# Layer norm statistics of attention's rounds: epsilon and first guess moved to GpSimd, the guess in one operation

## The chip, the cores and the metric

The kernel runs on one core of one Trainium2 chip. The metric is the device time of one execution in microseconds (us), lower is better. A core has five engines with queues of their own: TensorE (PE in the profile; its weight loads are PEld), VectorE (DVE), ScalarE (ACT), GpSimd (POOL) and SyncE (SP), which issues most of the transfers. They meet only in semaphores.

## The reference

A block of three sublayers on x of shape 8 x 256 x 256 in float32, each on a layer norm of its input without scale or shift:

```
def _layernorm(x, axis=-1, eps=1e-05):
    m = jnp.mean(x, axis=axis, keepdims=True)
    v = jnp.var(x, axis=axis, keepdims=True)
    return (x - m) / jnp.sqrt(v + eps)
...
    x = x + 0.5 * _L0_ffn_ref(_layernorm(x, axis=-1), ...)
    x = x + _L0_attn_ref(_layernorm(x, axis=-1), ...)
    x = x + 0.5 * _L0_ffn_ref(_layernorm(x, axis=-1), ...)
```

The feed-forward sublayer sends each token to one of 8 experts (256 to 512 to 256, SiLU gate), by the largest of 8 logits. Attention is causal, with 16 query heads of 16 elements in 4 groups that share a key and value head.

## The kernel before

The 2048 tokens lie in 16 tiles of 128, two to each of the 8 sequences ("batches"), with a token on each partition. The whole x stays in SBUF as the tile `xt`. There are three stages: the first feed-forward layer (up to about 128 us of the span), attention (to about 287 us) and the second feed-forward layer.

**Layer norm** is written out in small operations over columns, one column for each tile of tokens. `bn_stats` and `bn_aggr` give mean and variance in `mv`; epsilon is added into `ve`; a first guess of the inverse square root is taken from the bits of `ve` (read as an integer, shifted right by one bit into `hv`, and subtracted from a constant into `rs`); three Newton steps then refine `rs` with `nw` as their scratch tile. On GpSimd (`newton`) a step is four operations, on VectorE (`newton_dve`) three. Each operation waits for the one before it through the engine's own counter.

Outside attention's loop the three operations on `ve`, `hv` and `rs` stand in `ln_stats` (L415 to L418), which is called five times, always on VectorE: twice in the first stage and three times at the entry of attention.

**Attention** is a loop of 32 steps n, which are batch b = n // 4 and group g = n % 4, written out by hand on each engine; the order in the code is the order on the engine. TensorE computes scores twice: once in bf16 to find each row's maximum (`a_max_pe`, L1519 and L1523, seven steps ahead, in three chunks for each step, into two banks that take turns), and once to use them (`a_scores`, L1569). VectorE reduces each chunk to maxima (`a_max_dve`, L1535 and L1536) and frees its bank, and it divides and adds each step's output into `xt` (`a_heads_sum`, `a_heads_div`, `a_heads_add`: L1639, L1643, L1650). ScalarE takes the exponentials (L1579), GpSimd masks them (`a_mask`, L1588), and TensorE applies them to the values (`a_values`, L1601, L1604), which waits for the mask. `a_heads_pe` (L1630) transposes the output of the step before into a bank that VectorE must have emptied, so it waits for L1650. Each batch's queries and keys are projected (L1347, L1354) and split into three bf16 parts three batches ahead. VectorE does a part of that split (L1444, L1448), GpSimd another at g = 2 (`a_split_dve3`, L1452, L1454), and SyncE then issues twelve transfers (L1464, L1481) that stack the parts for `a_max_pe`.

**A round** is layer norm's work within the loop. In round b, at step 4b + 2, VectorE takes the statistics of the batch that attention finished (b - 1, for the second feed-forward layer) and finishes those of batch b + 5 (for attention itself). Its pieces lie between the other work of that step: `round_stats_done`, `round_aggr` (L518), `round_eps` (L522), then the two reductions of a chunk, `round_half` (L526), `round_guess` (L531). The last one increments `s_st[2]`. GpSimd's `round_newton` waits for that at step 4b + 3, behind the masks of step n + 1, and runs its twelve operations (L443 to L446). This holds for rounds 0 to 4. Round 5's Newton steps stand at n = 23 (two of them) and n = 24 (the third), and `route_scale` (L681) on VectorE at n = 25 waits for them; from there run the router's choice (L714 to L724), and TensorE's `first_ranks_pe` (L893), which waits for the choice. Round 6's statistics follow `route_scale` directly on VectorE, all in one piece (`round_stats`), and its Newton steps stand at n = 27, 28 and 29 on GpSimd. The last round (FINAL, 7) is wholly on VectorE, at the start of the second feed-forward layer.

```
                if g == 2 and b < B - 2:
                    round_aggr(b, seen)
...
                if g == 2 and b < B - 2:
                    round_eps(b, seen)
                for c in chunks(n, 2):
                    a_max_dve(c)
                if g == 2 and b < B - 2:
                    round_half(b, seen)
...
                if g == 2 and b < B - 2:
                    round_guess(b, seen)
```

Of the kernel before, what the change touches and what calls it, by code (L numbers as in the profile page):

```python
# [24 lines left out]
P = 128  # L25
# [134 lines left out]
def macaron(nc, x, wq, bq, wkv, bk, bv, router, wall, constf, constb, onerow,  # L160
            out):
    with ExitStack() as ctx:
# [29 lines left out]
        hv = sb("hv", [P, NT], I32)  # L192
# [214 lines left out]
        def ln_stats(k, i, seen):  # L407
# [3 lines left out]
            for t in range(t0, t1):  # L411
# [4 lines left out]
            link(nc.vector.tensor_scalar(hv[:, t0:t1], ve[:, t0:t1].bitcast(I32), 1, None,  # L416
                                         ALU.arith_shift_right), seen)
            nc.vector.tensor_scalar(rs[:, t0:t1], hv[:, t0:t1], -1.0, RSQRT_MAGIC,  # L418
# [96 lines left out]
        def round_aggr(b, seen):  # L515
            nc.vector.wait_ge(dve, seen[0])
            for t in round_tiles(b):
                mark(nc.vector.bn_aggr(mv[:, t, :], bn[:, t, :]), seen)  # L518

        def round_eps(b, seen):  # L520
            nc.vector.wait_ge(dve, seen[0])
            mark(nc.vector.tensor_scalar(of_round(ve[:], b), of_round(mv[:, :, 1], b), EPS, None, ALU.add), seen)  # L522

        def round_half(b, seen):
            nc.vector.wait_ge(dve, seen[0])
            mark(nc.vector.tensor_scalar(of_round(hv[:], b), of_round(ve[:].bitcast(I32), b), 1, None,  # L526
                                         ALU.arith_shift_right), seen)

        def round_guess(b, seen):
            nc.vector.wait_ge(dve, seen[0])  # L530
            nc.vector.tensor_scalar(of_round(rs[:], b), of_round(hv[:], b), -1.0, RSQRT_MAGIC,  # L531
                                    ALU.mult, ALU.add).then_inc(s_st[2], 1)

        def round_last(seen):

            round_stats(FINAL, seen)
            round_newton(FINAL, seen)

        def round_newton(b, seen, *part):
            eng, steps = (nc.vector, newton_dve) if b == FINAL else (nc.gpsimd, newton)  # L540
            eng.wait_ge(s_st[2], b + 1)
            steps(of_round(ve[:], b), of_round(rsf, b), of_round(nw[:], b), s_rs[2], seen, *part)

        def round_stats(b, seen):
# [3 lines left out]
            round_eps(b, seen)  # L548
            round_half(b, seen)
            round_guess(b, seen)  # L550
# [1403 lines left out]
        def _(v):  # L1954
# [62 lines left out]
            for n in range(NG * B):  # L2017
# [24 lines left out]
                if g == 2 and b < B - 2:  # L2042
                    round_eps(b, seen)
                for c in chunks(n, 2):
                    a_max_dve(c)
                if g == 2 and b < B - 2:
                    round_half(b, seen)
# [85 lines left out]
```

## Time and profile before

| | |
|---|---|
| time, median of 3 runs | 398.64 us (398.38 to 400.58) |
| span of the profiled execution, first to last instruction | 397.6 us |
| own time of the profiled execution | not given apart from its span |
| TensorE busy | 361.3 us, 91% |
| VectorE busy | 242.6 us, 61% |
| GpSimd busy | 169.8 us, 43% |
| ScalarE busy | 142.5 us, 36% |
| mean granted TensorE clock | 0.968 of full speed |
| chain that ended last, by engine | TensorE 68%, VectorE 20%, no other over 3% |

The span is one execution seen by the hardware profiler; the median is 1.0 us above it. Busy shares are means over three stages that differ: in a stage, what counts is which wait ends last on the engine that has the most work. Lines such as L522 are lines of the kernel before. An operation's duration in the trace holds everything from its start to its end, also time in which it is held up once started.

### The profile page before, as it was taken

How to read it: one execution, taken by the hardware profiler on the slowest of the kernel's cores; microseconds unless marked ns; L12 is line 12 of the kernel's file. 1: busy time of each engine (PE TensorE's matmuls, PEld its weight loads, DVE VectorE, ACT ScalarE, POOL GpSimd, SP SyncE). 2: the span in 40 equal slices, each digit the busy share in tenths (PEclk: the TensorE clock that was granted, in tenths of full speed). 3: DMA queues.
4: the chain of work that ended last, by engine and by line, in shares of the span. 5: the costliest groups of instructions: out<-in, count | busy, mean ns of one | idle time of the engine just before them, and what ended most of it. 6: DMA issues, size and time to landing. Idle time of an engine off the chain costs nothing.

```text
span 397.6 us, 8485 instructions
## 1 busy us (share of the span) xinstructions
PE 361.3 (91%) x3149; PEld 293.3 (74%) x3149; DVE 242.6 (61%) x773; ACT 142.5 (36%) x300; POOL 169.8 (43%) x291
## 2 busy tenths in 40 slices
PE   8679999999999778898999999899899999999980
PEld 4439999999967346576676666676599999999670
DVE  4887864222332766887989779789847874332220
ACT  2312111111120334675676757576434111111110
POOL 2040333565213243467767655565802424663111
PEclk9879999999999998999999999998989999999995
DMA  8959871249701644423616154100210111399100
GB/s 260 411 192 329 298 252 54 67 150 343 275 25 48 199 116 83 87 54 64 106 25 128 53 77 83 50 27 29 85 37 27 41 41 46 95 357 350 37 17 21
DMA packets 28099, 50.07 MB, mean 126 GB/s; under 512 B 4812, under 2 KB 21584, under 8 KB 27026
## 3 DMA queue, kind: packets, MB, share of 16 engines
q1 hardware_dynamic: 20082, 24.89, 22.7%
q0 software_dynamic: 4592, 21.76, 15.8%
q10 hardware_dynamic: 3376, 2.80, 2.4%
q8 instruction: 27, 0.44, 0.5%
q14 instruction: 22, 0.18, 0.2%
HBM read 34.95 MB, written 6.82 MB: 105 GB/s over the span
## 4 chain that ended last, share of the span: by engine, by line
PE 68%; DVE 20%; issue 3%; DMA 2%; SPq 2%; ACT 2%; ACTq 1%; POOL 1%; POOLq 0%; DVEq 0%
PE bank L1104 27%; PE bank L1130 14%; DVE mxa L1536 4%; PE bank L1347 4%; PE bank L577 3%; PE bank L1569 3%; PE bank L1519 3%; PE bank L1601 2%; PE bank L1094 2%; PE bank L1066 2%; PE bank L1630 2%; DVE area L1650 1%; SPq L1464 1%; DMA area<-x 1%; PE bank L1126 1%
## 5 line engine op out<-in xcount | busy, mean ns | idle before, releaser
L1104 PEld LDWEIGHTS bank<-area,W 128*128 128x128 f32 x1024 | 120.3, 194 | 4.0 <-ACT area L1207 2.5
L1104 PE MATMUL bank<-area,W 128*128 128x128 f32 x1024 | 121.2, 277 | 2.0 <-ACT area L1207 2.0
L1284 DVE TENSOR_TENSOR area<-area,bank 128x512 f32<-128x512 f32 x34 | 23.3, 687 | 68.8 <-issue 46.1
L1130 PE MATMUL bank<-W,area 128*128 128x256 f32 x256 | 60.9, 381 | 0.2 <-DVE area L1269 0.2
L1579 ACT ACTIVATE area<-bank 128x512 f32<-128x512 f32 x96 | 52.6, 597 | 19.0 <-PE bank L1569 18.8
L1588 POOL TENSOR_SCALAR_AFFINE_SELECT area<-area 128x512 f32<-128x512 f32 x64 | 40.6, 641 | 39.0 <-ACT area L1579 38.9
L1536 DVE TENSOR_REDUCE mxa<-bank 128x2 f32<-128x512 f32 (+2 forms) x96 | 51.8, 545 | 8.1 <-PE bank L1523 8.0
L1218 ACT ACTIVATE area<-bank 128x512 f32<-128x512 f32 x34 | 20.3, 597 | 97.9 <-PE bank L1104 91.4
L1130 PEld LDWEIGHTS bank<-W,area 128*128 128x128 f32 x256 | 46.1, 190 | 6.2 <-issue 1.2
L952 POOL DMA_INDIRECT out<-area,sidx x17 | 17.0, 1002 | 59.0 <-DVE area L1269 56.8
L952 POOL DMA_INDIRECT x2d<-area,sidx x17 | 16.9, 996 | 59.1 <-DVE area L1269 55.3
L1519 PE MATMUL bank<-area 96*128 96x192 bf16 (+3 forms) x256 | 34.0, 236 | 3.5 <-DVE mxa L1536 2.3
L1569 PE MATMUL bank<-area 97*128 97x256 bf16 x192 | 35.6, 276 | 0.0
L1269 DVE SCALAR_TENSOR_TENSOR area<-bank,ms,area 128x256 f32<-128x256 f32 x34 | 16.4, 481 | 27.9 <-PE bank L1130 25.5
L1207 ACT COPY area<-bank 128x256 f32<-128x256 f32 x34 | 12.6, 372 | 47.8 <-PE bank L1066 47.8
L1519 PEld LDWEIGHTS bank<-area 96*128 96x128 bf16 x256 | 17.3, 98 | 14.4 <-DVE mxa L1536 5.6
L940 POOL DMA_INDIRECT area<-x,gidx x18 | 17.6, 976 | 15.4 <-DVE sidx L766 10.3
L1523 PE MATMUL bank<-cb 128*128 128x128 bf16 (+1 forms) x96 | 23.1, 240 | 0.0
L585 ACT COPY area<-bank 128x512 f32<-128x512 f32 x16 | 9.4, 585 | 35.7 <-PE bank L577 35.7
L940 POOL DMA_INDIRECT area<-rows,gidx x18 | 18.2, 1010 | 7.1 <-issue 5.0
L577 PE MATMUL bank<-cf,area 128*128 128x128 f32 x96 | 17.5, 312 | 3.8 <-DVE area L562 3.1
L1601 PE MATMUL bank<-area,V 128*32 128x256 f32 x256 | 20.9, 398 | 0.0
(209 smaller groups left out, 540.0 us busy)
## 6 DMA issues: line engine op xcount, KB each, us to landing
W<-wall SPq DMA_DIRECT2D x24, 512.0 KB, 6.5
area<-area SPq DMA_DIRECT2D x42, 128.0 KB, 3.8
area<-x SPq DMA_DIRECT2D x8, 256.0 KB, 5.7
area<-x2d SPq DMA_DIRECT2D x8, 256.0 KB, 4.5
rows<-area ACTq DMA_DIRECT2D x8, 256.0 KB, 2.8
area<-JV SPq DMA_DIRECT2D x40, 32.0 KB, 3.5
area<-area SPq DMA_DIRECT2D x12, 64.0 KB, 2.7
area<-x,gidx POOLq DMA_INDIRECT x18, 2.8
```

Of the source, the lines that this page charges most:

```text
L577: last = nc.tensor.transpose(o[:, c, i * P:(i + 1) * P], src[:, i, c * P:(c + 1) * P], ident)
L940: nc.gpsimd.indirect_dma_start(dst, None, table, bass.IndirectOffsetOnAxis(ap=gidx[:, bass.ds(j, 1)], axis=0)).then_inc(done, 16)
L952: nc.gpsimd.indirect_dma_start(ffn_out[l], bass.IndirectOffsetOnAxis(ap=sidx[:, bass.ds(t, 1)], axis=0), ob[:, j % OB, :], None, bounds_ch ...
L1104: last = pe.matmul(ps[:, i * P:(i + 1) * P], W[:, w:w + P], xT[:, j % 2, c, :], start=(c == 0), stop=(c == C - 1))
L1130: last = pe.matmul(y, hT[:, n % 2, i, :], W[:, bass.ds(off + at, H)] if mixed(n) else W[:, off + at:off + at + H], start=(i == 0), stop=(i ...
L1284: v.tensor_tensor(out, sil[:, n % 2, :], bank[2 + n % 2][:], ALU.mult).then_inc(f_h[l], 1)
L1519: pe.matmul(o[:, 2 * P * h + at:2 * P * h + at + w], Qs[0:KROWS, r, 2 * g + h, i, :], Ks[0:KROWS, r, g, 0:w], start=(h == 0 and at == 0), ...
L1536: v.tensor_reduce(out[:, :, 3 - u], o[:, :, 0:(4 - u) * QW], AX.X, ALU.max).then_inc(a_am, 1)
L1569: last = pe.matmul(o, Ks[0:KROWS + 1, r, g, k0:k0 + P], Qs[0:KROWS + 1, r, 2 * g + h, i0:i0 + 2].rearrange("p i (m q) -> p i m q", m=2), s ...
L1579: a.activation(PT[:, n % 2, u * 512:(u + 1) * 512], bank[u][:], ACT.Exp, scale=D ** -0.5).then_inc(a_e, 1)
L1588: p.affine_select(out=src, in_=src, compare_op=ALU.is_ge, fill=0.0, base=0, pattern=[[0, HG], [1, P]], channel_multiplier=-1).then_inc(a_p ...
L1601: pe.matmul(bank[5][32 * h:32 * h + 32, c0:c0 + S].rearrange("p (u q) -> p u q", u=2), V[:, b % VB, 0, g, :], early[:, h], start=True, sto ...
```

## The change

Three edits. In `ln_stats` and everywhere else the guess is one operation that multiplies the bits of `ve`, read as an integer, by -0.5 and adds the constant, in place of a shift and a second operation; `hv` goes. In rounds 0 to 6, epsilon and guess leave VectorE and are done by GpSimd, in front of the first Newton step; VectorE's last operation of such a round is `bn_aggr`, which increments `s_st[2]`, and GpSimd waits for a count of them. In the last round both stay on VectorE.

```diff
@@ ln_stats
             link(nc.vector.tensor_scalar(ve[:, t0:t1], mv[:, t0:t1, 1], EPS, None, ALU.add), seen)
-            link(nc.vector.tensor_scalar(hv[:, t0:t1], ve[:, t0:t1].bitcast(I32), 1, None,
-                                         ALU.arith_shift_right), seen)
-            nc.vector.tensor_scalar(rs[:, t0:t1], hv[:, t0:t1], -1.0, RSQRT_MAGIC,
+            nc.vector.tensor_scalar(rs[:, t0:t1], ve[:, t0:t1].bitcast(I32), -0.5, RSQRT_MAGIC,
                                     ALU.mult, ALU.add).then_inc(s_st[k], 1)
@@ rounds
             for t in round_tiles(b):
-                mark(nc.vector.bn_aggr(mv[:, t, :], bn[:, t, :]), seen)
-
-        def round_eps(b, seen):
...
-        def round_half(b, seen):
...
-        def round_guess(b, seen):
...
+                last = nc.vector.bn_aggr(mv[:, t, :], bn[:, t, :])
+                last.then_inc(s_st[2], 1)
+
+        def aggregated(b):
+
+            return sum(len(round_tiles(i)) for i in (*range(B - 1), FINAL) if i <= b)
+
+        def round_guess(b, eng, count, seen):
+
+            eng.wait_ge(s_st[2], aggregated(b))
+            v = of_round(ve[:], b)
+            eng.tensor_scalar(v, of_round(mv[:, :, 1], b), EPS, None, ALU.add).then_inc(count, 1)
+            seen[0] += 1
+            eng.wait_ge(count, seen[0])
+            eng.tensor_scalar(of_round(rs[:], b), of_round(ve[:].bitcast(I32), b), -0.5, RSQRT_MAGIC,
+                              ALU.mult, ALU.add).then_inc(count, 1)
+            seen[0] += 1
+            eng.wait_ge(count, seen[0])
...
+        def round_newton(b, seen, steps=range(3)):
+
+            if 0 in steps:
+                round_guess(b, nc.gpsimd, pool, seen)
+            newton(of_round(ve[:], b), of_round(rsf, b), of_round(nw[:], b), s_rs[2], seen, steps)
@@ the loop on VectorE
-                if g == 2 and b < B - 2:
-                    round_eps(b, seen)
                 for c in chunks(n, 2):
                     a_max_dve(c)
-                if g == 2 and b < B - 2:
-                    round_half(b, seen)
```

The order on each engine shows what moves. VectorE in round 1, from the aggregation to the addition into `xt` that TensorE waits for, before:

```order
L518 BN_AGGR mv<-bn 128x2 x4
L522 TENSOR_SCALAR ve<-mv 128x2x2
L1535 TENSOR_REDUCE mxa<-bank 128x2
L1536 TENSOR_REDUCE mxa<-bank 128x2
L526 TENSOR_SCALAR hv<-ve 128x2x2
L531 TENSOR_SCALAR rs<-hv 128x2x2
L1639 RECIPROCAL rc<-bank 128x8
L1536 TENSOR_REDUCE mxa<-bank 128x2
L1643 TENSOR_TENSOR at<-bank,rc 128x128
L1650 TENSOR_TENSOR area<-area,at 128x2x64
```

and with the change (its lines are numbered one to three lower there):

```order
L515 BN_AGGR mv<-bn 128x2 x4
L1534 TENSOR_REDUCE mxa<-bank 128x2
L1535 TENSOR_REDUCE mxa<-bank 128x2
L1638 RECIPROCAL rc<-bank 128x8
L1535 TENSOR_REDUCE mxa<-bank 128x2
L1642 TENSOR_TENSOR at<-bank,rc 128x128
L1649 TENSOR_TENSOR area<-area,at 128x2x64
```

Three operations of VectorE are gone from in front of the chunk's reductions and the addition.

GpSimd around n = 23, round 5, where two Newton steps stand between the masks, before (`area` is the masked tile `PT`):

```order
L1588 AFFINE_SELECT area<-area 128x512 x8
L443 TENSOR_TENSOR nw<-rs 128x2
L444 TENSOR_TENSOR nw<-nw,ve 128x2
L445 TENSOR_SCALAR nw<-nw 128x2
L446 TENSOR_TENSOR rs<-rs,nw 128x2
```

and with the change:

```order
L1587 AFFINE_SELECT area<-area 128x512 x8
L526 TENSOR_SCALAR ve<-mv 128x2
L529 TENSOR_SCALAR rs<-ve 128x2
L440 TENSOR_TENSOR nw<-rs 128x2
L441 TENSOR_TENSOR nw<-nw,ve 128x2
```

Two operations of GpSimd stand in front of the first step, and so in front of the next masks.

## Rows read from the trace of the kernel before

**Rows 1.** Timeline of PE, round 1: start, us, operation, [idle before <- releaser]

```profile
195.33 0.34 PE L1519 MATMUL bank<-area 96*128 96x192 bf16 x2 [0.16 <-DVE mxa L1536]
...
197.57 0.41 PE L1630 MATMUL bank<-cf,OT 128*128 128x128 f32 x2 [0.43 <-DVE area L1650]
```

**Rows 2.** Timeline of DVE, round 1

```profile
193.89 0.85 DVE L522 TENSOR_SCALAR ve<-mv 128x4 f32<-128x4 f32 x1
...
195.19 0.20 DVE L526 TENSOR_SCALAR hv<-ve 128x4 int32<-128x4 int32 x1
195.42 0.54 DVE L531 TENSOR_SCALAR rs<-hv 128x4 int32<-128x4 int32 x1
...
196.86 0.57 DVE L1650 TENSOR_TENSOR area<-area,at 128x128 f32<-128x128 f32 x1
```

**Rows 3.** Timeline of POOL, round 1

```profile
193.57 1.15 POOL L1452 TENSOR_TENSOR area<-area 128x512 bf16<-128x512 f32 x1
...
195.30 0.64 POOL L1588 TENSOR_SCALAR_AFFINE_SELECT area<-area 128x512 f32<-128x512 f32 x1
```

**Rows 4.** Timeline of DVE, round 5, with GpSimd idle

```profile
259.55 0.17 DVE L522 TENSOR_SCALAR ve<-mv 128x2 f32<-128x2 f32 x1
```

**Rows 5.** Timeline of PE, round 0

```profile
179.82 0.34 PE L1519 MATMUL bank<-area 96*128 96x128 bf16 x4 [0.65 <-DVE mxa L1536]
...
180.59 0.41 PE L1630 MATMUL bank<-cf,OT 128*128 128x128 f32 x2 [0.32 <-DVE area L1650]
```

**Rows 6.** Timeline of PE: a batch's first chunks, rounds 2 and 5

```profile
203.97 0.38 PE L1519 MATMUL bank<-area 96*128 96x256 bf16 x2
...
253.95 0.39 PE L1519 MATMUL bank<-area 96*128 96x256 bf16 x2 [1.19 <-DMA area<-JV]
```

**Rows 7.** Timeline of SP's queue: the last transfer of round 1's stack

```profile
198.97 0.60 SPq L1481 DMA_DIRECT2D area<-JV  x1
```

**Rows 8.** Chain that ended last: start, us, what; round 4's last transfer

```profile
251.39 2.52 DMA area<-JV
```

**Rows 9.** The same chain, at two calls of ln_stats

```profile
25.32 0.18 DVE hv L416
...
130.23 0.18 DVE hv L416
```

**Rows 10.** Timeline of POOL: round 5's first Newton step and the masks behind two

```profile
262.75 0.19 POOL L443 TENSOR_TENSOR nw<-rs 128x2 f32<-128x2 f32 x1
...
265.00 1.22 POOL L1588 TENSOR_SCALAR_AFFINE_SELECT area<-area 128x512 f32<-128x512 f32 x2
```

**Rows 11.** Timeline of DVE, from route_scale through round 6

```profile
267.44 0.57 DVE L681 TENSOR_TENSOR sg<-lg,rs 128x80 f32<-128x80 f32 x1 [0.31 <-POOL rs L446]
...
268.99 0.53 DVE L522 TENSOR_SCALAR ve<-mv 128x2 f32<-128x2 f32 x1
269.56 0.17 DVE L526 TENSOR_SCALAR hv<-ve 128x2 int32<-128x2 int32 x1
269.76 0.17 DVE L531 TENSOR_SCALAR rs<-hv 128x2 int32<-128x2 int32 x1
```

**Rows 12.** Timeline of PE, late in the attention loop

```profile
266.52 0.64 PE L1601 MATMUL bank<-area,V 128*32 128x256 f32 x8
...
273.11 0.41 PE L893 MATMUL bank<-oh,cb 128*128 128x8 bf16 x10 [0.72 <-DVE oh L724]
```

**Rows 13.** Timeline of POOL, masks behind the Newton steps of round 2

```profile
217.51 1.22 POOL L1588 TENSOR_SCALAR_AFFINE_SELECT area<-area 128x512 f32<-128x512 f32 x2
```

**Rows 14.** Timeline of PE, the operation that waits for those masks

```profile
222.74 0.64 PE L1601 MATMUL bank<-area,V 128*32 128x256 f32 x8
```

**Rows 15.** Windows: us, busy of PE, PEld, DVE, ACT, POOL, then PEclk, DMA, GB/s

```profile
273.00:276.00 3.00, 2.89 (x32) 2.03 (x36) 2.76 (x12) 1.09 (x3) 1.07 (x5) 0.57 0.00 0
```

**Rows 16.** Timeline of PE, six matmuls of scores behind the wait and later

```profile
274.23 1.49 PE L1569 MATMUL bank<-area 97*128 97x256 bf16 x6
...
277.25 0.82 PE L1569 MATMUL bank<-area 97*128 97x256 bf16 x6
```

More of the change, by code:

```diff
@@ L191, in macaron @@
         ve = sb("ve", [P, NT])
-        hv = sb("hv", [P, NT], I32)
         rs = sb("rs", [P, NT], I32)
@@ L517, in round_aggr @@
             for t in round_tiles(b):
-                mark(nc.vector.bn_aggr(mv[:, t, :], bn[:, t, :]), seen)
-        def round_eps(b, seen):
-            nc.vector.wait_ge(dve, seen[0])
-            mark(nc.vector.tensor_scalar(of_round(ve[:], b), of_round(mv[:, :, 1], b), EPS, None, ALU.add), seen)
-        def round_half(b, seen):
-            nc.vector.wait_ge(dve, seen[0])
-            mark(nc.vector.tensor_scalar(of_round(hv[:], b), of_round(ve[:].bitcast(I32), b), 1, None,
-                                         ALU.arith_shift_right), seen)
-        def round_guess(b, seen):
-            nc.vector.wait_ge(dve, seen[0])
-            nc.vector.tensor_scalar(of_round(rs[:], b), of_round(hv[:], b), -1.0, RSQRT_MAGIC,
-                                    ALU.mult, ALU.add).then_inc(s_st[2], 1)
+                last = nc.vector.bn_aggr(mv[:, t, :], bn[:, t, :])
[12 more added lines that the diff above has]
+            eng.wait_ge(count, seen[0])
         def round_last(seen):
             round_stats(FINAL, seen)
[L537 to L542, printed above, removed]
+            round_guess(FINAL, nc.vector, dve, seen)
+            newton_dve(of_round(ve[:], FINAL), of_round(rsf, FINAL), of_round(nw[:], FINAL), s_rs[2], seen)
+        def round_newton(b, seen, steps=range(3)):
+            if 0 in steps:
+                round_guess(b, nc.gpsimd, pool, seen)
+            newton(of_round(ve[:], b), of_round(rsf, b), of_round(nw[:], b), s_rs[2], seen, steps)
         def round_stats(b, seen):
@@ L547, in round_stats @@
             round_aggr(b, seen)
-            round_eps(b, seen)
-            round_half(b, seen)
-            round_guess(b, seen)
         def ln_apply(b, eng=nc.vector, which=range(TB)):
@@ L2041, in _ @@
                     a_neg_copy(b + 1)
-                if g == 2 and b < B - 2:
-                    round_eps(b, seen)
                 for c in chunks(n, 2):
                     a_max_dve(c)
-                if g == 2 and b < B - 2:
-                    round_half(b, seen)
                 if g == 0 and b + 1 < B:
@@ L2051, in _ @@
                     round_stats_next(b, seen)
-                if g == 2 and b < B - 2:
-                    round_guess(b, seen)
                 if n == LATE:
```

## The prediction, as it was put on record

> **What bounds the kernel now.** The chain that ended last is read first: TensorE holds 68% of it and VectorE 20% (table above). The two feed-forward stages are TensorE's matmuls back to back, and the change does nothing inside them. VectorE's share lies in two places: the short serial stretches in front of a stage, and the attention loop. In the loop, the timeline of TensorE shows what VectorE costs it in a round. In round 1 TensorE stands idle twice: 0.16 us for a bank of the maxima, and 0.43 us for the addition L1650 [rows 1]. Rounds 2, 3 and 4 show the same two waits within 0.01 us. Only these waits can be won; everything else that VectorE does there is beside TensorE's work, although the chain runs through VectorE for some 10 us of each round.
>
> The timeline of VectorE shows why it is late. The three operations that go, or move, last 0.85, 0.20 and 0.54 us for 4 columns [rows 2]. The same kind lasts 0.17 us in round 5, where GpSimd is idle [rows 4]. The rest is time spent held: L522 ends at 194.74, and GpSimd's L1452 ended at 194.72; L531 ends at 195.96, and GpSimd's mask ended at 195.94 [rows 2, 3]. So such an operation of VectorE, started while one of GpSimd runs, stays until that one is over. The Trainium skill's "GPSIMD Engine Reference" (Key points) names the cause: shared SBUF interfaces, contended by VectorE's two-port modes and its operations with two SBUF inputs.
>
> **The change, part by part.** Durations are from one execution with a span of 397.6 us. The median of the runs is 398.64, 1.0 above; the trace has no own time for that execution, so the differences are taken off 398.64.
>
> *The guess in one operation in ln_stats.* Five calls lose one operation of 0.18 us with 0.02 us behind it [rows 9]. Two of them stand on the chain: in front of the first expert tile, and where VectorE normalises the first batch of attention while TensorE has only warming matmuls. Gain 2 x 0.20 = 0.4 us. The first call is covered by TensorE's transposes and logits (VectorE waits for them anyway), the other two by the projections for batches 0 and 1, which VectorE waits for afterwards. The one operation that goes in the last round runs beside an expert tile's matmuls: nothing.
>
> *Rounds 1 to 3.* VectorE loses 0.85 us in front of the chunk of three-quarter width's bank, and in all 0.85 + 0.13 + 0.54 + 0.04 between operations = 1.56 us in front of L1650 (the 0.13 is L526 less its overlap with the reduction before). The first wait is 0.16 us and needs 0.16. The second: L1650 ends 0.59 + 0.02 us too late in all, and has 1.56 us to come forward. Part of that is given back: the reduction in front of it needs a chunk from TensorE, and L1650 itself reads two SBUF operands, so it can be held up in turn by the mask of 195.30 to 195.94 [rows 3]. Even released at 195.94 it ends at about 196.3, and TensorE, 0.16 early, wants it at about 197.0. So both waits go: 0.59 us for each of three rounds, 1.8 us. TensorE is then limited by its own order.
>
> *Round 0.* The same with other numbers: 0.65 and 0.32 us of wait [rows 5], 0.97 us gained.
>
> *Round 4.* It has the same 0.58 us of waits, but they win nothing. One step into round 5 TensorE waits 1.19 us for a transfer [rows 6] whose stack SyncE began to issue before this round's statistics, as soon as TensorE had finished the scores that used its place; the last one lands at 251.39 + 2.52 = 253.91 [rows 8]. The transfer moves with TensorE's earlier work, so the gains of rounds 0 to 3 pass through and this one only lengthens the wait.
>
> *GpSimd.* It gains two operations in each of seven rounds. Eight operations of Newton and their waits take 265.00 - 262.75 = 2.25 us, so one costs 0.28 us [rows 10] and two 0.56. No row shows an integer input on GpSimd. On VectorE the integer form costs as much as the float one (0.17 and 0.17, [rows 11]), so I take 0.28 for both; the bounds are 0.19 (an operation without its wait, [rows 10]) and 1.15 us (the longest single elementwise operation in this loop, on 512 elements, [rows 3]). In rounds 0 to 4 nothing waits for it: the masks behind Newton end at 218.73 and the matmuls that need them start at 222.74 [rows 13, 14], 4.0 us of cover, 3.4 once TensorE is 0.59 faster. Without it each such round would lose what is over. VectorE's work has no wait on Newton there; the normalisation that follows it is GpSimd's own, with a step or more of room. SP's and ACT's queues are not touched. In round 6 the two operations fall at n = 27 into time in which GpSimd waits for exponentials.
>
> *Round 5 and 6, the end of the loop.* Here GpSimd is on the path. Two Newton operations more at n = 23 push the masks at 265.00 by 0.56, and the matmuls at 266.52 that need the second one by about 0.3 [rows 10, 12]. They also push `route_scale`, which already waits 0.31 us for GpSimd, by 0.56 [rows 11]. Behind it VectorE loses round 6's three operations, 0.53 + 0.17 + 0.17 and 0.06 between = 0.93 us [rows 11]. So the router's choice is there 0.93 - 0.56 = 0.37 us earlier, and TensorE, which waited 0.72 us for it [rows 12], is ready for it at about the same time (0.72 less the 0.3 lost). Gain 0.4 us.
>
> **The sum:** 0.4 + 1.8 + 0.97 + 0.37 = 3.5 us, **395.1 us**. With the bounds for GpSimd's two operations (0.38 to 2.3 us in place of 0.56) the last term is +0.55 to -1.4: 394.9 to 396.9.
>
> The Trainium skill speaks against such a move. "GPSIMD Engine Reference" (Engine selection) sends elementwise work to VectorE and calls GpSimd about twice as slow with two inputs, near line rate with one. The rows give 0.28 against 0.20 us for such an operation with its wait, 1.4 times. With twice VectorE's 0.20, two would take 0.80, and the sum would be 3.3 us in place of 3.5.
>
> **The rivals.**
>
> *The holding moves to other operations.* VectorE's next operation with two SBUF operands takes over the waits, and only the unheld cost of the three, 3 x 0.17 = 0.5 us, is won in each round. For it: L1650 lasts 0.57 us in round 1 for 128 elements, less than the 0.85 for four, but more than the unheld 0.17 [rows 2, 4]. Against it: the reductions in between read PSUM and show no holding. Four rounds give 4 x 0.5 = 2.0 instead of 2.8: 395.9 us. By the rule of "GPSIMD Engine Reference" (Key points) cited above this is what would happen, since L1650 has two SBUF inputs.
>
> *Transfers become the bound.* If the stack for batch b + 3 arrived just in time, a faster round would end in that wait. Round 1's last transfer is issued at 198.97 and by round 4's row takes 2.52 us to land, 201.5; TensorE wants it at 203.97 [rows 6 to 8]. That is 2.5 us of room, of which 0.6 is used in each round and won back by the next, since the issues start with TensorE's scores. If it bound all the same from round 1, 0.4 + 0.97 + 0.37 = 1.8 is left: 396.9 us.
>
> *TensorE's clock comes out ahead.* Behind the 0.72 us wait the granted clock was 0.57 for 3 us, which is the 1.2 GHz level for most of them [rows 15]; the six matmuls of scores took 1.49 us there and 0.82 later [rows 16]. With the wait gone the fall may go too. It cost 0.67 there and about 0.6 on the value matmuls and others: 395.1 - 1.3 = 393.8. Against it: the clock fell in other stretches without such a wait directly before, and not behind the 1.19 us wait [rows 6].
>
> *The clock falls once more.* Round 4's wait grows to 1.19 + 0.58 = 1.8 us. A fall behind it costs some 1.3 us as above: 396.4.
>
> *Slower: the integer guess is slow on GpSimd.* If the two new operations took X us in place of 0.56, the end of the loop is late one for one, and from X = 3.4 each of rounds 0 to 3 (and the masks behind them) loses X - 3.4. The time is 398.64 - (0.4 + 2.8 + 0.93 - X) + 4 (X - 3.4). It is above the time before from X = 3.6 and above 400.6 from X = 4. At 4.2 it is 401.9. For it: no row has this form on GpSimd. Against it: twelve float forms of the same size took 0.19 each, and it would need some twenty times that.
>
> **How the numbers follow.** A measurement of this kernel can tell about 0.5%, 2.0 us, from no change: faster is under 396.6, slower over 400.6. Chances: forecast 0.49; holding moves 0.14; clock ahead 0.12; transfers bind 0.12; clock falls once more 0.09; slow on GpSimd 0.04. Below 396.6 lie the forecast, its neighbours at 395.9 and 393.8, and most of 396.4: 0.78. Within 0.5% lie the transfers and the rest: 0.18. Slower 0.04. The range runs from 393.3, the clock's case of 393.8 with half a microsecond for the other executions' spread, to 397.3, the transfers' case and GpSimd's upper bound (both 396.9) without the 0.4 us of ln_stats; the slow case is left out.
>
> **What would show it.** In the profile after, L1519 and L1630 of rounds 1 to 3 have no idle time before them that VectorE ended, a round is 16.4 us in place of 17.0, and VectorE has no small operation of over 0.3 us there. L1650 should still come before TensorE wants it. GpSimd's new operations take 0.2 us each. The wait for the transfer in round 5 grows to about 1.8 us. L893 starts 3.5 us earlier. Wrong would be: a wait of L1630 for L1650 that stays, an idle TensorE in front of L1601 for a mask in rounds 1 to 4, or `route_scale` later against the end of its exponentials by more than 0.6 us.

## The result, and the profile after

| | before | with the change |
|---|---|---|
| time, median of 20 runs each | 399.24 us (396.93 to 403.15) | 397.83 us (396.70 to 399.55) |
| ratio, 95% interval | | 0.9965 (0.9950 to 0.9979) |
| own time of the profiled execution | not given apart from its span | 397.72 us |
| span of it | 397.6 us | 396.0 us |
| TensorE busy | 361.3 us, 91% | 357.7 us, 90% |
| VectorE busy | 242.6 us, 61% | 233.6 us, 59% |
| GpSimd busy | 169.8 us, 43% | 173.9 us, 44% |
| chain: TensorE, VectorE, transfers | 68%, 20%, under 3% | 65%, 13%, 7% |

The change is worth 0.2% to 0.5%, 0.8 to 2.0 us. The forecast was 395.1 with a range from 393.3 to 397.3; 397.83 lies outside it. The kernel before itself came out at 399.24, 0.6 us above the 398.64 that the forecast was taken off; so it forecast a gain of 3.5 us, and 1.4 was measured.

To see where the time went I lay the two traces side by side at TensorE's value matmuls, the first operation of each step n (L1601 before, L1600 after). The **lead** is the time by which a kernel starts step n earlier than the kernel before; what it gains between two steps is the change of its lead. Each figure compares one profiled execution with one.

| stretch | lead gained, us | forecast |
|---|---|---|
| n = 0 to 4 (round 0) | 1.22 | 0.97 |
| n = 4 to 8 (round 1) | -0.02 | 0.59 |
| n = 8 to 12 (round 2) | 0.77 | 0.59 |
| n = 12 to 16 (round 3) | 0.75 | 0.59 |
| n = 16 to 20 (round 4) | 0.95 | 0.58 |
| n = 20 to 22 (wait for the stack, and behind it) | -2.85 | -0.58 |
| n = 24 to 28, 28 to 31 | 1.04, -1.42 | together 0.37 |
| n = 0 to 31 | 0.44 | 3.1 |

Rounds 0 to 3 gave together 2.72 us; the forecast had 2.77 (with 3 x 0.59 taken as 1.8). In round 2 neither wait of [rows 1] is there, as the timeline of TensorE after shows:

```profile
209.66 0.33 PE L1518 MATMUL bank<-area 96*128 96x192 bf16 x2
...
211.28 0.38 PE L1629 MATMUL bank<-cf,OT 128*128 128x128 f32 x2
```

In round 3 a wait of 0.15 us for the addition is left. A round now takes 16.2 us (rounds 2 and 3), where the forecast had 16.4; round 1 still takes 17.0. GpSimd does its new operations in 0.23 and 0.20 us, the integer form no slower than the others (timeline of GpSimd after, round 2, 4 columns):

```profile
211.69 0.23 POOL L526 TENSOR_SCALAR ve<-mv 128x4 f32<-128x4 f32 x1
212.01 0.20 POOL L529 TENSOR_SCALAR rs<-ve 128x4 int32<-128x4 int32 x1
```

The lead of 4.81 us at n = 20 (1.14 of it brought from ahead of attention) then meets the stack of batch 7. SyncE begins to issue it at 239.03, 3.86 us earlier than before (242.89), but TensorE arrives 4.8 us earlier. The queue of SyncE after, its first and last row, and then TensorE's wait:

```profile
239.03 1.85 SPq L1463 DMA_DIRECT2D area<-area  x3
...
247.81 0.60 SPq L1480 DMA_DIRECT2D area<-JV  x1
```

```profile
250.43 0.39 PE L1518 MATMUL bank<-area 96*128 96x256 bf16 x2 [2.48 <-DMA area<-JV]
```

The wait was 1.19 [rows 6]. Of the 1.3 us, 0.95 is round 4's own gain, which the forecast gave up; 0.3 is the transfers taking 11.35 us from the first row to the last landing (250.38) in place of 11.02 (242.89 to 253.91). Then the granted clock, which was 1.00 there before, falls for some 3.4 us. Windows of the kernel after (columns as in [rows 15]):

```profile
244.00:248.00 4.00, 3.90 (x42) 2.40 (x41) 3.33 (x11) 1.97 (x6) 2.85 (x16) 1.00 0.37 84
248.00:252.00 4.00, 1.57 (x10) 1.08 (x10) 1.05 (x3) 1.18 (x2) 1.71 (x3) 0.85 0.16 41
252.00:256.00 4.00, 4.00 (x41) 2.93 (x40) 2.38 (x9) 2.06 (x4) 1.19 (x2) 0.73 0.01 2
```

That is the 1.2 GHz level for most of a stretch in which TensorE had full work; it costs 1.5 us (lead 3.5 once the wait is paid, 1.96 at n = 22).

Two smaller losses. In round 1 TensorE waits again, in other places than before, so that 0.46 us is lost by n = 6 and won back by n = 8 (timeline of TensorE after):

```profile
188.89 0.66 PE L576 MATMUL bank<-cf,area 128*128 128x128 f32 x4 [0.33 <-DVE mT L1554]
191.66 0.41 PE L1629 MATMUL bank<-cf,OT 128*128 128x128 f32 x2 [0.45 <-DVE area L1649]
```

At the end of the loop GpSimd is late for the masks of n = 25 by 0.24 us and for those of n = 29 by 1.18. The profile names no releaser for the second ("issue"); that it is the masks is read from the times, since TensorE starts 0.21 us behind their end here and 0.21 or 0.22 behind it in four of the runs below. Of the 1.18 us, 0.57 is not the move's: every run below that has round 6 on VectorE waits 0.57 us there. The rest is the two operations, and one of Newton's that is held for 1.00 us while VectorE runs a product of bf16 tiles that the round's shift in time has put beside it. Timelines after of TensorE, GpSimd and VectorE:

```profile
264.97 0.64 PE L1600 MATMUL bank<-area,V 128*32 128x256 f32 x8 [0.24 <-POOL area L1587]
...
275.70 0.64 PE L1600 MATMUL bank<-area,V 128*32 128x256 f32 x8 [1.18 <-issue]
```

```profile
272.86 1.00 POOL L442 TENSOR_SCALAR nw<-nw 128x2 f32<-128x2 f32 x1
273.95 0.20 POOL L443 TENSOR_TENSOR rs<-rs,nw 128x2 f32<-128x2 f32 x1
274.22 1.27 POOL L1587 TENSOR_SCALAR_AFFINE_SELECT area<-area 128x512 f32<-128x512 f32 x2
```

```profile
272.74 1.07 DVE L737 TENSOR_TENSOR JV<-oh,vals 128x880 bf16<-128x880 bf16 x1
```

Of what lies ahead of attention nothing is shown as a gain: n = 0 is 1.14 us earlier in this profile, and 0.33 us later in a second execution of the same kernel (below). The difference is there before any instruction that the change touches. Four transposes of the first tiles, before:

```profile
8.33 1.12 PE L577 MATMUL bank<-cf,area 128*128 128x128 f32 x4
```

and in the profiled execution after:

```profile
7.91 0.66 PE L576 MATMUL bank<-cf,area 128*128 128x128 f32 x4
```

Such transposes take over 0.9 us up to about 10 us in the first, and only up to about 5 us in the second. The two durations are in about the ratio of those at the two levels of the clock in [rows 16]. But the profile's clock column reads 1.00 for both executions in that stretch, so that TensorE's clock rose later in one is likely and not shown.

### The profile page after: what moved, and what is told of

Its sections match the earlier page's. It is cut to its first block, busy times and chain, and to the rows that moved or that the text cites. A ratio compares the mean times of both kernels' runs of the same rounds, so it can differ in the third digit from the quotient of the medians.

```text
span 396.0 us, 8468 instructions
## 1 busy us (share of the span) xinstructions
PE 357.7 (90%) x3145; PEld 291.5 (74%) x3149; DVE 233.6 (59%) x746; ACT 142.7 (36%) x300; POOL 173.9 (44%) x305
## 4 chain that ended last, share of the span: by engine, by line
PE 65%; DVE 13%; DMA 7%; issue 6%; SPq 3%; POOL 2%; ACT 1%; ACTq 1%; POOLq 0%; DVEq 0%
PE bank L1103 26%; PE bank L1129 13%; PE bank L1518 4%; PE bank L1346 3%; PE bank L1568 3%; DVE mxa L1535 2%; PE bank L1600 2%; DMA area<-x2d 2%; PE bank L1065 2%; PE bank L1093 2%; PE bank L576 2%; DMA area<-x 2%; PE bank L1629 1%; DMA x2d<-area,sidx 1%; PE bank L658 1%
## 5 line engine op out<-in xcount | busy, mean ns | idle before, releaser
L1268 DVE SCALAR_TENSOR_TENSOR area<-bank,ms,area 128x256 f32<-128x256 f32 x34 | 16.4, 481 | 27.7 <-PE bank L1129 25.2
L1600 PE MATMUL bank<-area,V 128*32 128x256 f32 x256 | 20.9, 398 | 1.4 <-issue 1.2
L576 PE MATMUL bank<-cf,area 128*128 128x128 f32 x96 | 16.7, 301 | 4.2 <-DVE area L561 3.2
```

Source lines behind the costliest of these rows:

```text
L576: last = nc.tensor.transpose(o[:, c, i * P:(i + 1) * P], src[:, i, c * P:(c + 1) * P], ident)
L1600: pe.matmul(bank[5][32 * h:32 * h + 32, c0:c0 + S].rearrange("p (u q) -> p u q", u=2), V[:, b % VB, 0, g, :], early[:, h], start=True, sto ...
```

## The experiments

Each ran beside the kernel before on the same chip. "n = 0 to 31" and the like are leads gained, from one profiled execution each; where a kernel was run twice they agree within 0.1 us (the changed kernel 0.44 and 0.44, round 0 on VectorE 2.74 and 2.83). The kernel before was profiled once without an edit, but its run with warm matmuls, the same up to n = 20, stays within 0.02 us of it until there. Medians scatter more: single times of one kernel lie up to 6.2 us apart. The ratio is to the kernel before, with its interval; several of these intervals overlap, and such runs are not told apart by time.

| run | 0 to 16 | 0 to 24 | 24 to 31 | 0 to 31 | median, us | ratio (95%) |
|---|---|---|---|---|---|---|
| changed, again | 2.74 | 0.79 | -0.35 | 0.44 | 397.95 | 0.9944 (0.9921 to 0.9968) |
| one operation only | 2.57 | 0.78 | -0.47 | 0.31 | 398.40 | 0.9954 (0.9926 to 0.9983) |
| warm in the wait | 2.74 | 2.40 | -0.35 | 2.05 | 397.08 | 0.9950 (0.9918 to 0.9981) |
| rows written later | 2.75 | 1.32 | -0.34 | 0.98 | 397.02 | 0.9937 (0.9908 to 0.9965) |
| move, two operations | 2.95 | 1.06 | -0.57 | 0.49 | 397.67 | 0.9949 (0.9918 to 0.9980) |
| round 0 on VectorE | 3.49 | 3.13 | -0.39 | 2.74 | 396.16 | 0.9911 (0.9877 to 0.9944) |
| the same again | 3.51 | 3.18 | -0.35 | 2.83 | 396.72 | 0.9919 (0.9892 to 0.9947) |
| before, with warm | -0.02 | -0.82 | -0.51 | -1.33 | 400.74 | 1.0007 (0.9974 to 1.0039) |
| all mended | 3.50 | 3.64 | -0.89 | 2.75 | 395.58 | 0.9884 (0.9843 to 0.9924) |
| rounds 0 and 5 on VectorE | 3.46 | 1.61 | 0.26 | 1.87 | 396.22 | 0.9890 (0.9863 to 0.9918) |
| 0 and 5, warm, rows | 3.48 | 3.64 | 0.26 | 3.90 | 394.60 | 0.9867 (0.9848 to 0.9886) |
| one operation, warm, rows | 2.48 | 2.31 | -0.48 | 1.83 | 397.18 | 0.9918 (0.9893 to 0.9944) |

The kernel before had medians of 400.17, 399.93 and 399.92 in the three groups.

**The changed kernel again** (no edit).

> The changed kernel once more, as the yardstick for the other runs on this chip. Theory A (the loop's rounds win about 3.7 us, and the wait for the last batch's transfers, the clock's fall behind it and GpSimd's later masks take back about 3.2): ratio 0.996 to 0.998 to the kernel before, TensorE idle 2 to 3 us in front of batch 7's first chunk, granted clock 0.5 for some 3.4 us behind it, matmuls of the values at step 16 some 2.7 us further ahead of the kernel before than at step 0. Theory B (the rounds won little, and what shows in the first trace is one execution's start): those matmuls no further ahead at step 16 than at step 0 by more than 1 us.

Same leads, same wait (2.49 us), same fall of the clock (0.63 from 252 to 256), and 1.16 us at n = 29. Only the start differs: the first expert matmul starts at 28.54 us against 27.37. The first transposes here are the long ones of the kernel before, up to past 9.5 us.

**One operation only**: the kernel before with the shorter guess, all of it still on VectorE.

```diff
-            mark(nc.vector.tensor_scalar(of_round(hv[:], b), of_round(ve[:].bitcast(I32), b), 1, None,
-                                         ALU.arith_shift_right), seen)
-            nc.vector.tensor_scalar(of_round(rs[:], b), of_round(hv[:], b), -1.0, RSQRT_MAGIC,
+            nc.vector.tensor_scalar(of_round(rs[:], b), of_round(ve[:].bitcast(I32), b), -0.5, RSQRT_MAGIC,
                                     ALU.mult, ALU.add).then_inc(s_st[2], 1)
```

> Only the guess in one operation, everywhere; in the rounds epsilon and guess stay on VectorE. Theory A: each round loses only the short shift, 0.13 to 0.20 us on VectorE's way to L1650, so at most 0.2 us for each of rounds 0 to 3, and 0.4 us in front of the stages; by step 16 some 0.6 to 0.9 us more than at step 0, most of it lost again in the transfer wait: ratio 0.998 to 1.000. Theory B' (the holding of the third operation depends on when it starts, and starting 0.2 us earlier only lengthens it): nothing in the rounds at all, 0.4 us in all, ratio 0.999 to 1.000.

Both theories missed: at most 0.2 us for each round was said, or nothing. It gains 2.57 us to n = 16, nearly as much as the whole change: 1.23 in round 0 and 0.44 to 0.46 in each of rounds 1 to 3. The ratio, 0.9954, is likewise lower than the 0.998 to 1.000 of both. Timeline of VectorE, round 1:

```profile
192.92 0.86 DVE L520 TENSOR_SCALAR ve<-mv 128x4 f32<-128x4 f32 x1
...
194.23 0.20 DVE L529 TENSOR_SCALAR rs<-ve 128x4 int32<-128x4 int32 x1
...
195.32 0.29 DVE L1647 TENSOR_TENSOR area<-area,at 128x128 f32<-128x128 f32 x1
```

Epsilon is held as long as before (0.86). The guess comes 0.2 us sooner, at 194.23, ahead of GpSimd's mask, which starts at 194.34; before, it started 0.12 us behind the mask [rows 2, 3]. So it takes 0.20 in place of 0.54, and the addition behind it is no longer held either (0.29, was 0.57). One 0.2 us operation gone thus removes 0.82 us of VectorE's time (0.20 + 0.34 + 0.28), and with it the 0.43 us wait of [rows 1]; the 0.16 us wait stays.

**Move with two operations**: the changed kernel, but the guess in two, the half as a multiplication by 0.5 that GpSimd can do.

```diff
+            eng.tensor_scalar(of_round(hv[:], b), of_round(ve[:].bitcast(I32), b), 0.5, None,
+                              ALU.mult).then_inc(count, 1)
...
-            eng.tensor_scalar(of_round(rs[:], b), of_round(ve[:].bitcast(I32), b), -0.5, RSQRT_MAGIC,
+            eng.tensor_scalar(of_round(rs[:], b), of_round(hv[:], b), -1.0, RSQRT_MAGIC,
```

> The move without the one-operation guess: GpSimd takes epsilon, half and guess in rounds 0 to 6 (the shift as a multiplication by 0.5, so that GpSimd can do it; 0.2 to 0.28 us), the layer norms outside the rounds take two operations as before. Lead over the kernel before of TensorE's value matmuls, gained from n = 0 to n = 16. Theory A (VectorE's three operations leave the rounds with all that was held; what GpSimd gets is covered): 2.6 to 2.8, as in the changed kernel (2.74), of it 0.75 in each of rounds 2 and 3; round 1 may lose 0.1 to 0.3 more than the 0.46 there, since GpSimd's masks come one operation later. Rival (it is the shorter guess that wins, as in the run with one operation only, 2.57): at most 1.3. At the tail the value matmuls of n = 29 wait 0.2 to 0.3 longer than 1.17 by theory A. Time 397.5 to 398.5 by theory A, 399 or more by the rival.

2.95 us, more than theory A's 2.6 to 2.8; the rival's 1.3 is out. Rounds 2 and 3 give 0.76 and 0.75 as in the changed kernel. Either half of the change alone therefore wins nearly everything up to n = 16: they remove the same holding. GpSimd's third operation costs nothing in the rounds, and round 1 loses less than with two (0.23 at the most, not 0.46, and at n = 8 it is 0.2 ahead): the loss there is no steady price of GpSimd's length, but hangs on what meets what. At the tail the waits for masks grew: 1.40 us at n = 29, 0.2 more than in the changed kernel, as theory A had it, and 1.00 at n = 25 in place of 0.24, which it had not; n = 24 to 27 took 8.61 us against 8.20.

**Round 0 on VectorE**: the changed kernel, but round 0's epsilon and one-operation guess stay where they were.

```diff
+ON_DVE = (0,)
...
+                if g == 2 and b < B - 2 and b in ON_DVE:
+                    dve_eps(b, seen)
                 for c in chunks(n, 2):
                     a_max_dve(c)
+                if g == 2 and b < B - 2 and b in ON_DVE:
+                    dve_guess(b, seen)
```

> The changed kernel, but round 0 has epsilon and the one-operation guess on VectorE. Theory A: the 0.46 us that the changed kernel loses at n = 6 comes from round 0's two added operations on GpSimd, which push the masks of n = 4 and 5 beside VectorE's L1649 (0.68 instead of 0.29). Then the waits at n = 6 (0.28 to 0.33 before the running maximum's transposes, 0.4 before the output's) are gone, round 0 still wins 1.2, and the lead gained from n = 0 to n = 16 is 3.1 to 3.3 instead of 2.74, with n = 8 at 1.65 instead of 1.23. Rival (the loss comes of TensorE's earlier start in round 1 whoever computes the guess): 2.7. Of what is won before n = 20 the transfer wait ahead of n = 21 takes all, so the lead gained to n = 24 is 0.6 to 0.9, and the time is within 0.5 us of the changed kernel's by either theory.

Theory A holds, and by more than it asked: 3.49 to n = 16, and n = 8 at 1.98. Timelines of VectorE (the addition of n = 5) and GpSimd (the masks beside it) in the changed kernel:

```profile
186.13 0.73 DVE L1649 TENSOR_TENSOR area<-area,at 128x128 f32<-128x128 f32 x1
```

```profile
186.08 0.64 POOL L1587 TENSOR_SCALAR_AFFINE_SELECT area<-area 128x512 f32<-128x512 f32 x1
```

and with round 0 on VectorE:

```profile
185.60 0.28 DVE L1661 TENSOR_TENSOR area<-area,at 128x128 f32<-128x128 f32 x1
```

```profile
184.99 0.64 POOL L1599 TENSOR_SCALAR_AFFINE_SELECT area<-area 128x512 f32<-128x512 f32 x1
```

So GpSimd's two operations of round 0 push its queue (masks and L561's normalisation) until a mask lies on VectorE's addition. Of TensorE's two waits in round 1 the first, 0.33 us, is gone without them, and the second is 0.15 in place of 0.45. The part of the expectation on the transfer failed: it said that the stack's wait would take all of it, 0.6 to 0.9 at n = 24, and 3.13 was kept. The wait is as long (2.50 us), since the issue moves with TensorE; but the clock did not fall behind it, which is 1.6 us of the difference to the changed kernel's 0.79.

**The same again**, for the clock.

> A repeat of the run with round 0 on VectorE, for the clock: there the wait for the stack was 2.50 us and the clock did not fall behind it, while it fell in the changed kernel twice behind 2.48 and 2.49. Theory A (nothing in the order of the work differs at n = 21; whether the clock falls depends on when the wait comes, not on the kernel): n = 0 to n = 16 again 3.5; the fall may come or not, and the lead at n = 31 is 2.7 without it and 1.1 to 1.2 with it. Rival (the kernel itself keeps the clock there): no fall, 2.7.

Again no fall behind a wait of 2.47 us, 2.83 at n = 31. The next run, whose instructions are the same up to n = 22, did fall. Windows from 248 to 256 us of this run and of that one:

```profile
248.00:252.00 4.00, 1.53 (x15) 1.00 (x13) 0.74 (x2) 0.91 (x2) 2.14 (x5) 1.00 0.20 50
252.00:256.00 4.00, 4.00 (x61) 2.96 (x61) 3.88 (x14) 3.09 (x7) 1.46 (x3) 1.00 0.03 6
```

```profile
248.00:252.00 4.00, 2.18 (x27) 1.38 (x27) 1.65 (x5) 1.14 (x3) 1.47 (x3) 0.90 0.12 33
252.00:256.00 4.00, 4.00 (x39) 3.13 (x39) 2.56 (x9) 1.97 (x4) 0.95 (x2) 0.68 0.03 6
```

So nothing in the order of the work up to the wait decides it. The expectation's theory, that it hangs on when the wait comes, was not tested further; the cause is open. Of eight profiled executions with a wait of 1.97 to 2.50 us there, the clock fell in six and not in two; behind 1.19 us (the kernel before) and in the five in which warm matmuls fill the wait it never did.

**Rounds 0 and 5 on VectorE.** The edit is `ON_DVE = (0, B - 3)`.

> The changed kernel, with rounds 0 and 5 on VectorE (one-operation guess), 1 to 4 and 6 on GpSimd. From n = 24 to n = 27 every run with round 5 on GpSimd took 8.2 us (waits of 0.4 for the maxima and 0.24 for a mask), every one with it on VectorE 7.6 (but 8.0 with all mended); from n = 27 to n = 31 those with round 6 on GpSimd 11.1 to 11.3, those on VectorE 12.0. Theory A (each round's loss is its own): 3.5 gained from n = 0 to n = 16, 3.1 at n = 24, then 7.6 and 11.3, so 3.3 to 3.5 gained at n = 31, against 2.74 with round 0 alone on VectorE, if the clock does not fall at n = 21; 1.6 less where it does. Rival (the tail's waits only change place): 2.5 to 2.8 without a fall.

With the fall, 1.87 at n = 31; theory A had 3.3 to 3.5, less 1.6, so 1.7 to 1.9. The stretch from n = 24 to 27 took 7.60 and from 27 to 31 11.27, both as it said: the mask at n = 25 is in time once GpSimd is rid of round 5's two operations, and the gain stays.

**Warm in the wait**: the changed kernel with ten matmuls that compute nothing ahead of the wait at n = 21.

```diff
                     a_scores(n + 1, 0)
+                if n == NG * (B - 3) + 1:
+                    warm(10, bank[6])
```

> The changed kernel with ten warming matmuls (2.2 us) put into TensorE's wait for batch 7's transfers, so that it works there in place of standing idle. Theory A: the wait itself stays as long (the transfers land when they did), but the granted clock stays at 1.00 behind it; the matmuls of the values at steps 21 to 24 are 1.5 us earlier than in the changed kernel, and 1.0 to 1.5 us of that reach the end: 0.996 or less of the changed kernel's time. Theory B (the stretch behind is set by VectorE or GpSimd anyhow, and the end of the loop swallows it): within 0.4 us of the changed kernel.

They leave 0.33 us of the 2.49, and the clock stays up. The lead at n = 24 is 1.6 us above that of the changed kernel, and it is kept to n = 31. Whether it reaches the end is not shown: by the medians the time is 0.998 of the changed kernel's (397.08 to 397.95), where 0.996 or less was expected, and the two ratios to the kernel before, 0.9950 and 0.9944, are the same within their intervals. In this profile the stretch from n = 31 to the end took 116.0 us against 114.5 and 114.7 in the two of the changed kernel: at the start of the second feed-forward stage the granted clock was low for 6.8 us (0.50 from 282 to 288 us) instead of 3.4. Timeline of TensorE in this run, and windows:

```profile
247.26 2.32 PE L874 MATMUL bank<-cb 128*128 128x512 bf16 x10
249.91 0.39 PE L1518 MATMUL bank<-area 96*128 96x256 bf16 x2 [0.33 <-DMA area<-JV]
```

```profile
248.00:252.00 4.00, 3.67 (x40) 1.99 (x39) 1.56 (x5) 1.22 (x4) 1.38 (x3) 1.00 0.15 38
252.00:256.00 4.00, 4.00 (x53) 3.25 (x50) 3.90 (x16) 3.04 (x7) 1.67 (x3) 1.00 0.22 69
```

**The kernel before with warm.** The same edit.

> The kernel before, with the ten matmuls of the run with a warm wait at n = 21. In the kernel before the wait for the stack is 1.19 us and no fall of the clock follows it. Theory A (the matmuls win by keeping the clock, not by themselves): the lead over the kernel before gained from n = 0 to n = 24 is within 0.2 of zero and the time is within 0.5 us of the kernel before's (the fall at 273 may shift). Rival (the matmuls speed up something else): 1 us or more gained, as the changed kernel gained 1.6 by them.

A miss in size: I had not set the ten matmuls' 2.3 us against a wait of 1.19. They end after the stack has landed, and L1519 starts at 254.73 in place of 253.95: 0.77 us lost. That they gain nothing by themselves holds. The run shows something else. It keeps the clock at 273 too, where the kernel before is slow [rows 15], and gains 1.0 us from n = 27 to 28 by it; by n = 30 it has lost 1.5 again. The kernel before with its fall takes 11.54 us from n = 27 to 31, this one without it 12.04. So the fall there cost nothing. With the clock up TensorE stands idle four times that the kernel before does not: 0.57 us at n = 29, 0.56 and 0.36 for `R` and 0.26 for `area` of VectorE. And VectorE's addition at n = 28 takes 0.75 us in place of 0.29, since it now starts beside a mask.

**Rows written later**: batch 3's rows go out at n = 21, not at n = 18, to leave the transfer engines to the stack.

```diff
-                    write_rows(a, b - 1)
+                    if b != B - 4:
+                        write_rows(a, b - 1)
+                if n == NG * (B - 3) + 1:
+                    write_rows(a, B - 5)
```

> The changed kernel with ScalarE's write of batch 3's finished rows (256 KB) moved from step 18 to step 21, out of the time in which the transfers of batch 7's stack run. Theory A1 (the transfers for batch 7 share the DMA engines with that write, which is why SyncE's issue stalls there for 1.5 to 2 us): the last transfer lands 1 to 2 us earlier, the wait shrinks from 2.5 to about 1 us, the clock may stay up, total 1 to 3 us faster than the changed kernel. Theory A2 (the stall has another cause, the stack's own transfers): landing within 0.3 us of the changed kernel relative to its first issue, same time.

The last transfer lands 10.85 us after the first issue instead of 11.35, and the wait is 1.97 instead of 2.49. That lies between A1 (1 to 2 us) and A2 (under 0.3): half a microsecond of the wait was that write. One issue of the stack is still held up for 1.86 us (2.06 in the changed kernel), so that has another cause, which stays open. The clock fell all the same (1.32 at n = 24).

**All mended**: rounds 0, 5 and 6 on VectorE, warm matmuls, later rows.

> The changed kernel with rounds 0, 5 and 6 on VectorE (one-operation guess), the ten matmuls in the wait at n = 21, and batch 3's rows written at n = 21 instead of n = 18. Theory A adds up: 3.2 gained from n = 0 to n = 16, 4.1 to n = 20, then 0.7 to 0.9 given back to the transfer, no fall of the clock, so 3.3 to 3.5 at n = 24 (warm alone 2.39, rows alone 1.32); after it no wait for a mask at n = 25 (0.24) and a wait at n = 29 of 0.6 or less instead of 1.17, so 3.0 to 3.6 at n = 31 (warm alone 2.05). Its span would be about 1 us below the run with the warm wait (395.4) if it starts attention as early: 394 to 395; time 395.5 to 396.5. Rival (the tail is bound elsewhere, by the rounds' router and transfers): no more than 2.4 at n = 31, time 397 as with the warm wait alone.

3.50 and 3.64 are somewhat above the 3.2 and the 3.3 to 3.5 expected, but 2.75 at n = 31 is below the 3.0 to 3.6: n = 24 to 27 took 8.0 us, although round 5 is on VectorE (7.6 in the other such runs), with a wait of 0.37 us at n = 27 for the transfer of the transposed maxima, and n = 27 to 31 took 12.01. Every run with round 6 on VectorE took 12.0 there with the clock up, every one with it on GpSimd 11.1 to 11.3, waits for the masks included. So round 6 gains about 0.75 us by the move.

**Rounds 0 and 5, warm, rows**: `ON_DVE = (0, B - 3)` and the two edits above.

> The same with the ten matmuls in the wait at n = 21 and batch 3's rows written at n = 21. Theory A: 3.5 gained at n = 16, 3.6 at n = 24 (as with all mended), and 3.7 to 3.9 at n = 31; the fastest of all, 395.0 to 395.6. Rival (later rows or warm matmuls cost at the tail what they win before it, as all mended suggests with 8.0 from n = 24 to n = 27 and 0.37 of wait for the transposed maxima at n = 27): 3.3 or less at n = 31, no better than the run before this one.

3.90 us at n = 31, the upper end of theory A, and 394.60 us: faster than before by 1.3% (1.1% to 1.5%), and than the changed kernel, whose intervals to the kernel before (0.9950 to 0.9979, 0.9921 to 0.9968) lie clear of this one's. Against rounds 0 and 5 on VectorE without the two edits the intervals overlap.

**One operation, warm, rows**: the kernel before with the shorter guess and the same two edits.

> All on VectorE with the one-operation guess, with the ten matmuls and the later rows: what is left to the move itself. Theory A: 2.57 gained from n = 0 to n = 16 as in the run with one operation only, against 3.5 with rounds 1 to 4 on GpSimd; the transfer wait is smaller by what is gained less, so 2.4 to 2.8 at n = 24, and 12.0 from n = 27 to n = 31, so 1.8 to 2.4 at n = 31. Rival (the transfer bounds, so that the move is worth nothing once the clock is kept): within 0.2 us of the lead of the run with rounds 0 and 5 on VectorE, warm and rows.

2.31 at n = 24 is just under theory A's 2.4, 1.83 at n = 31 within it. Against the run before this, the move of rounds 1 to 4 and 6 is worth 3.90 - 1.83 = 2.1 us once nothing takes it back, and the ratios, 0.9867 and 0.9918, say the same with intervals that just miss each other; in the change as it was made it was worth 0.44 - 0.31 = 0.1 in the loop.

## Why the prediction was wrong

In the loop 3.1 us were forecast and 0.44 measured. Of the 2.7 us that are missing, 1.6 is a fall of the clock behind the stack's wait, which the sum put at nothing; 0.75 is the end of the loop, mostly round 5's two operations on GpSimd (0.6); 0.3 is a longer issue of the stack. The rounds before that came out as summed, though not each by itself. In detail:

- **Rounds 0 to 3** held as a sum (2.72 for 2.77). Round 0 and rounds 2 and 3 each gave 0.2 us more than their rows of waits; round 1 gave nothing. The step that failed in round 1 is that GpSimd's two operations "are covered, since the masks behind Newton have 4.0 us before TensorE needs them". They are covered against TensorE (no wait for a mask in rounds 1 to 4), but not against VectorE: what they push lands beside other operations of VectorE and holds those. So L1629 waited for L1649 in round 1, which the prediction had named as a sign of being wrong. Round 0 on VectorE shows the cause, with 0.75 us more to n = 16.
- **That the three operations must leave VectorE** to end the holding of the guess and the addition was wrong. It was a matter of when they start: without the 0.2 us shift, the guess slips in ahead of the mask. Epsilon stays held, and the 0.16 us wait stays with it.
- **"The gains of rounds 0 to 3 pass through" the transfer**: nearly. 0.3 us was lost to a longer issue, and round 4's own gain (0.95 rather than 0.58) was given up as forecast. The wait reached 2.48 us instead of 1.8.
- **The clock falls once more behind it**: a rival at 0.09, priced 1.3 us; it cost 1.5 to 1.6. Warm in the wait gives it back in the loop, and the same matmuls gain nothing in the kernel before, where no fall is to be avoided. That shows the cause of the loss; why the clock falls behind such a wait in one execution and not in another stays open, and no run has a wait between 1.19 and 1.97 us, so what 1.8 would have done is not known. It should have had a larger chance: the chain of steps that lengthens a wait with every microsecond won was in the forecast itself. This is the largest single error.
- **The clock comes out ahead at 273.5**, priced at 1.3 us: it did, with the 0.72 us wait gone, and gained nothing, as the kernel before with warm shows.
- **The end of the loop**: forecast 0.37, measured -0.38 from n = 24. Round 5's two operations on GpSimd cost 0.6 us (8.2 against 7.6 from n = 24 to 27), not a shift of 0.3 that the router's own wait absorbs. The router's matmuls L892 start 2.0 us earlier than before, not 3.5. Round 6's move gains 0.75 against VectorE with the same clock, but the kernel before was not at that level: its slow clock had it at 11.54. The term read a stretch that the clock had bent.
- **GpSimd's price** was right: 0.23 and 0.20 us for the new operations, the bounds up to 1.15 unneeded. The Trainium skill's "GPSIMD Engine Reference" (Engine selection) puts only operations with two inputs at about twice VectorE's, and those with one near line rate. The two new operations have one input, and the trace agrees: 0.20 to 0.23 us on GpSimd, 0.17 to 0.20 on VectorE when nobody holds them. So the prediction's 0.80 for both by that page was not what the page says of them. The rival by its Key points (other two-input operations are held next) did happen, but mainly in round 1, which lost its 0.6 us by it, and at the end of the loop. That rule names two inputs or a two-port mode; the three operations that were held in the kernel before have one input each, and no run shows in which mode they ran.
- **ln_stats**, 0.4 us: not shown. From the first expert matmul to n = 0 the kernel before took 138.97 us, the changed kernel 139.21 and 139.51. Five of the fourteen profiled executions have the long transposes up to past 9 us (see above), and their first expert matmul starts at 28.35 to 28.75 us; in the nine others it is 27.22 to 27.63. All three kernels with two operations in `ln_stats` are among the five, but so are two with one, the changed kernel again and rounds 0 and 5 with warm and rows. Among the five, those two start it 0.2 us earlier on average, which is what the call in front of it was to give; two executions against three do not show it.
- **The median** moved by more than the loop: 1.4 us, and 2.2 in the group of its second run, against 0.44. Part of it may be how often the start is the slow one; single profiled executions can't show that, and it stays open.
- **A slip in the chances**: forecast, holding and clock ahead make 0.75, so the 0.78 below 396.6 holds a third of the case at 396.4, and not "most" of it.

## What to carry to other kernels

Before costing a small operation of VectorE at its busy time, look at what GpSimd runs beside it: starting 0.2 us earlier can be worth 0.8, and work moved to an idle GpSimd pushes that engine's queue onto someone else's operations. When a gain runs into a transfer, ask not only whether the wait grows but what TensorE's clock does behind it. A few matmuls that compute nothing kept it up behind that wait in all five runs that had them; they should be sized to the wait and no longer, since in the kernel before they cost 0.8 us. Look at each instance of a repeated edit apart: here the moves of rounds 1 to 4 and 6 gained (together 2.1 us), that of round 0 cost 0.75 us in the round behind it, and that of round 5 cost 0.6 us. The right subset with the wait filled and the rows written later was 5.3 us below the kernel before, where the change as it was made was 1.4 to 2.2 below it.

## What the runs showed of the hardware that was not expected

- The holding goes both ways. GpSimd's operation on 128x2 elements took 1.00 us beside VectorE's product of 128x880 bf16 elements (1.07 us), and 0.75 and 0.65 beside the next two (128x640); with nothing large beside it, it takes 0.19 to 0.23.
- Behind a wait of 2.40 to 2.50 us, with the same instructions up to it, the granted clock fell in one execution and stayed in two others. Of all eight with 1.97 to 2.50 us it fell in six.
- A fall of the clock that costs TensorE 1.0 us cost the kernel nothing at n = 27 to 31 (11.54 us with it, 12.04 without), since TensorE would have waited anyway.
